# Three sums instead of two for the expert outputs of a decoder layer

## What was changed

The expert outputs go to three sums. On chip there are slot rows of 16 experts in four places and output tiles of 8 experts. The third sum is zeroed with the second at the start. At the end three sums are read: GpSimd adds the second and third (VectorE for batch 0), and VectorE adds the first to that for each batch.

```diff
-YS = 2
+YS = 3
 EU = 16
-XU = 8
+XU = 16
...
+YU = 8
+
+SUM_OF = [s % YS for s in range(EU - 1)] + [1]
+ADDED_LAST = [max(u for u in (*range(s), *range(s - EU, 0)) if SUM_OF[u] == SUM_OF[s]) for s in range(EU)]
...
-        xg = v2s[:, :, :].rearrange("p a n -> p (a n)")[:, 0:XU * ROW].rearrange("p (s n) -> p s n", s=XU)
+        xg = [home[:, :, :].rearrange("p a n -> p (a n)")[:, first * XG * ROW:(first + 1) * XG * ROW].rearrange("p (s n) -> p s n", s=XG)
+              for home, first in ((v2s, 0), (v2s, 1), (v2s, 2), (zT, 0))]
...
+        yo1 = x1T[:, :, :].rearrange("p c (b n) -> p (c b) n", b=2)
+        yos = [yo[:, s, :] for s in range(YU // 2)] + [yo1[:, s, :] for s in range(YU // 2)]
...
-                for dst, src in ((fin, sums[0]), (fin1, sums[1])):
+                for dst, src in ((fin, sums[0]), (fin1, sums[1]), (fin2, sums[2])):
                     sp.dma_start(dst[b], src[rows, :].rearrange("(p t) n -> p t n", p=P)).then_inc(f_in[b], 16)
...
-            for i in range(4):
-                pool.dma_start(sums[1][i * 1024:(i + 1) * 1024, :].rearrange("(a p) n -> p a n", p=P),
-                               zero[:, 0:D].rearrange("p (o n) -> p o n", o=1).to_broadcast([P, 8, D])).then_inc(zero_out, 16)
+            for zeroed in sums[1:]:
+                for i in range(4):
+                    pool.dma_start(zeroed[i * 1024:(i + 1) * 1024, :].rearrange("(a p) n -> p a n", p=P),
+                                   zero[:, 0:D].rearrange("p (o n) -> p o n", o=1).to_broadcast([P, 8, D])).then_inc(zero_out, 16)
...
-                    if s >= YS:
-                        pool.wait_ge(y_add[s - YS], 16 * (r + 1))
+                    last = ADDED_LAST[s]
+                    if last >= 0:
+                        pool.wait_ge(y_add[last], 16 * (r + 1))
...
-                    pool.indirect_dma_start(out=sums[s % YS], out_offset=bass.IndirectOffsetOnAxis(ap=idx_add[:, s:s + 1], axis=0),
-                                            in_=yo[:, s % PU, :], in_offset=None, compute_op=ALU.add).then_inc(y_add[s], 16)
+                    pool.indirect_dma_start(out=sums[SUM_OF[s]], out_offset=bass.IndirectOffsetOnAxis(ap=idx_add[:, s:s + 1], axis=0),
+                                            in_=yos[s % YU], in_offset=None, compute_op=ALU.add).then_inc(y_add[s], 16)
...
-            def total(b):
-                pool.wait_ge(f_in[b], 32)
-                nc.gpsimd.tensor_tensor(fin[b], fin[b], fin1[b], ALU.add).then_inc(f_sum[1], 1)
+            def later_sums(b):
+                pool.wait_ge(f_in[b], 16 * YS)
+                nc.gpsimd.tensor_tensor(fin2[b], fin1[b], fin2[b], ALU.add).then_inc(f_later, 1)
...
-                if s >= PU or not first_turn:
-
-                    v.wait_ge(y_add[(s - PU) % EU], 16 * (r + 1 if s >= PU else r))
+                if s >= YU or not first_turn:
+
+                    v.wait_ge(y_add[(s - YU) % EU], 16 * (r + 1 if s >= YU else r))
...
-                if b % 2 == 0:
-                    v.wait_ge(f_in[b], 32)
-                    nc.vector.tensor_tensor(fin[b], fin[b], fin1[b], ALU.add).then_inc(f_sum[0], 1)
-                v.wait_ge(f_sum[b % 2], b // 2 + 1)
+                if b == 0:
+                    v.wait_ge(f_in[0], 16 * YS)
+                    nc.vector.tensor_tensor(fin2[0], fin1[0], fin2[0], ALU.add).then_inc(f_later0, 1)
+                    v.wait_ge(f_later0, 1)
+                else:
+                    v.wait_ge(f_later, b)
+                nc.vector.tensor_tensor(fin[b], fin[b], fin2[b], ALU.add).then_inc(f_sum, 1)
+                v.wait_ge(f_sum, b + 1)
```

More of the change, by code:

```diff
@@ L354, in build @@
                  k2s[:, 0, :, :], k2s[:, 1, :, :], parts[:, 0, :, :], parts[:, 1, :, :])]
+        fin2 = [home[:, i:i + 2, :].rearrange("p a (b n) -> p (a b) n", b=2)
+                for home in (v2s[:, :, :].rearrange("p a (c n) -> p (a c) n", c=2), zT) for i in range(0, UNITS, 2)]
         mvf = sb("mvf", [P, B, NT, 2])
@@ L431, in build @@
         f_in = [sem(f"f_in{i}") for i in range(B)]
-        f_sum = [sem("f_sum0"), sem("f_sum1")]
+        f_sum = sem("f_sum")
+        f_later = sem("f_later")
+        f_later0 = sem("f_later0")
         f_stat = sem("f_stat")
@@ L648, in load_tokens @@
             def load_tokens(n, s):
-                sp.dma_start(xg[:, s:s + XG, :], slots[0:SLOTS, :].rearrange("(p e) n -> p e n", e=E)[:, bass.ds(n, XG), :]
+                sp.dma_start(xg[s // XG], slots[0:SLOTS, :].rearrange("(p e) n -> p e n", e=E)[:, bass.ds(n, XG), :]
                              ).then_inc(xg_in[s // XG], 16)
@@ L773, in part @@
                     pool.wait_ge(rows_done, at.batch + 1)
-                    pool.wait_ge(zero_out, 16 * (6 + E // 8))
+                    pool.wait_ge(zero_out, 16 * (4 * (YS - 1) + YS + E // 8))
                     alone(pool)
@@ L789, in _ @@
                     part(FIRST, kind, n)
-            for i in range(4):
-                pool.dma_start(sums[1][i * 1024:(i + 1) * 1024, :].rearrange("(a p) n -> p a n", p=P),
-                               zero[:, 0:D].rearrange("p (o n) -> p o n", o=1).to_broadcast([P, 8, D])).then_inc(zero_out, 16)
-            for i in range(2):
+            for zeroed in sums[1:]:
+                for i in range(4):
+                    pool.dma_start(zeroed[i * 1024:(i + 1) * 1024, :].rearrange("(a p) n -> p a n", p=P),
+                                   zero[:, 0:D].rearrange("p (o n) -> p o n", o=1).to_broadcast([P, 8, D])).then_inc(zero_out, 16)
+            for i in range(YS):
                 pool.dma_start(sums[i][TOK:NROW, :], zero[:, 0:D]).then_inc(zero_out, 16)
@@ L808, in add @@
                     pool.wait_ge(e_yo, r * EU + s + 1)
-                    if s >= YS:
-                        pool.wait_ge(y_add[s - YS], 16 * (r + 1))
+                    last = ADDED_LAST[s]
+                    if last >= 0:
+                        pool.wait_ge(y_add[last], 16 * (r + 1))
                     elif not first_turn:
-                        pool.wait_ge(y_add[s - YS], 16 * r)
+                        pool.wait_ge(y_add[last], 16 * r)
                     alone(pool)
-                    pool.indirect_dma_start(out=sums[s % YS], out_offset=bass.IndirectOffsetOnAxis(ap=idx_add[:, s:s + 1], axis=0),
-                                            in_=yo[:, s % PU, :], in_offset=None, compute_op=ALU.add).then_inc(y_add[s], 16)
+                    pool.indirect_dma_start(out=sums[SUM_OF[s]], out_offset=bass.IndirectOffsetOnAxis(ap=idx_add[:, s:s + 1], axis=0),
+                                            in_=yos[s % YU], in_offset=None, compute_op=ALU.add).then_inc(y_add[s], 16)
             add(0, first_turn=True)
@@ L827, in inverse @@
                 nc.gpsimd.tensor_tensor(rstdf[:, b, :], varf[:, b, :], minus_half[:], ALU.pow).then_inc(f_rstd, 1)
-            total(1)
-            for b in range(0, B, 2):
+            for b in range(1, 3):
+                later_sums(b)
+            for b in range(B):
                 inverse(b)
                 if b + 3 < B:
-                    total(b + 3)
-                inverse(b + 1)
+                    later_sums(b + 3)
         @block.tensor
@@ L1070, in tokens @@
                 for c in range(DC):
-                    i = nc.tensor.transpose(bank_of(s)[:, c * P:(c + 1) * P], xg[:, s % XU, c * P:(c + 1) * P], ident[:])
+                    i = nc.tensor.transpose(bank_of(s)[:, c * P:(c + 1) * P], xg[s % XU // XG][:, s % XG, c * P:(c + 1) * P], ident[:])
                 i.then_inc(e_tr, 1)
@@ L1449, in output @@
                 v.wait_ge(e_down, n + 1)
-                if s >= PU or not first_turn:
-                    v.wait_ge(y_add[(s - PU) % EU], 16 * (r + 1 if s >= PU else r))
-                nc.vector.tensor_copy(idx_add[:, s % EU:s % EU + 1], xg[:, slot, ROW - 1:ROW])
-                nc.vector.tensor_scalar(yo[:, s % PU, :], out_of(s)[:, 0:D], xg[:, slot, bass.ds(n + D, 1)], None,
+                if s >= YU or not first_turn:
+                    v.wait_ge(y_add[(s - YU) % EU], 16 * (r + 1 if s >= YU else r))
+                rows_in = xg[slot // XG][:, slot % XG, :]
+                nc.vector.tensor_copy(idx_add[:, s % EU:s % EU + 1], rows_in[:, ROW - 1:ROW])
+                nc.vector.tensor_scalar(yos[s % YU], out_of(s)[:, 0:D], rows_in[:, bass.ds(n + D, 1)], None,
                                         ALU.mult).then_inc(e_yo, 1)
```

## The computation

```python
w, idx = jax.lax.top_k(probs, TOP_K)            # TOP_K = 8 of E = 64
w = (w / jnp.sum(w, axis=-1, keepdims=True)).astype(x.dtype)
...
slot = jnp.minimum(pos, CAPACITY)               # CAPACITY = 128
buf = jnp.zeros((E, CAPACITY + 1, H), x.dtype).at[e_flat, slot].set(x[tok])
gu_e = jnp.einsum('ech,ehf->ecf', buf, expert_gate_up_w)
act = _silu(gu_e[..., :I]) * gu_e[..., I:]
out_e = jnp.einsum('eci,eih->ech', act, expert_down_w)
y = out_e[e_flat, slot] * w_flat[:, None]
y = jnp.where((pos < CAPACITY)[:, None], y, jnp.zeros_like(y))
y = y.reshape(T, TOP_K, H).sum(axis=1)
return (y + shared).reshape(B, S, H)
...
x = _layernorm(x + _L0_ffn_ref(x, ...), axis=-1)
```

## Where the time went without the edit

| | |
|---|---|
| time, median of 3 | 2159.76 us (2158.42 to 2162.62) |
| the profiled execution | 2167.4 us, its span 2165.2 us |
| busy over the span | PE 86%, DVE 59%, ACT 46%, POOL 21% |
| DMA over the span | 169.34 MB, mean 78 GB/s |
| chain that ended last, by engine | PE 71%, DMA 10%, DVE 8%, ACT 4%, POOL 2% |
| the experts, from the first add to the landing of the last | 1920.58 to 2125.23 us |

### Profiler output for the unedited kernel

The page is one execution under the profiler, slowest core; times in us unless marked ns, Lnnn a source line. Parts: engine busy times, 40 slices in busy tenths (PEclk is TensorE's granted clock), DMA queues, the critical chain, the costliest instruction groups (busy, mean ns, idle before and its releaser), DMA issues.

```text
span 2165.2 us, 32683 instructions
## 1 busy us (share of the span) xinstructions
PE 1872.9 (86%) x10400; PEld 1053.2 (49%) x10400; DVE 1271.6 (59%) x2773; ACT 987.0 (46%) x2353; POOL 449.1 (21%) x424
## 2 busy tenths in 40 slices
PE   7879998999999998999899989998999898646670
PEld 3235634564455535554465345634563455445560
DVE  3546674667566656765666657674767564323344
ACT  1437443653466254734573447453744475011123
POOL 1130033001410051005100510033002300444455
PEclk8689999999999999989999999999999999867785
DMA  5139111120212030202030212011211202257767
GB/s 156 40 136 230 41 50 70 35 55 21 88 41 59 1 108 31 57 13 106 23 65 15 86 43 55 25 59 71 44 36 38 80 7 102 74 172 204 204 138 247
DMA packets 72453, 169.34 MB, mean 78 GB/s; under 512 B 14864, under 2 KB 32528, under 8 KB 71632
## 3 DMA queue, kind: packets, MB, share of 16 engines
q1 hardware_dynamic: 47408, 101.62, 15.6%
q0 software_dynamic: 24864, 65.46, 11.0%
HBM read 82.33 MB, written 84.31 MB: 77 GB/s over the span
## 4 chain that ended last, share of the span: by engine, by line
PE 71%; DMA 10%; DVE 8%; issue 5%; ACT 4%; POOL 2%; SPq 0%; DVEq 0%; ACTq 0%; POOLq 0%
PE G L859 32%; DMA sum<-xT,idx_add 9%; PE G L1007 7%; PE T L999 7%; PE T L926 6%; PE S L989 6%; PE S L902 4%; PE S L916 4%; DVE probs L1365 2%; PE G L933 2%; DVE negmax L1359 2%; PE S L980 1%; POOL slots L778 1%; ACT probs L1124 1%; ACT pT L518 1%
## 5 line engine op out<-in xcount | busy, mean ns | idle before, releaser
L1359 DVE TENSOR_REDUCE negmax<-S 128x1 f32<-128x512 f32 x512 | 322.9, 683 | 166.7 <-PE S L902 161.6
L1169 ACT ACTIVATE pT<-S 128x512 f32<-128x512 f32 x512 | 272.1, 601 | 218.6 <-PE S L916 217.3
L778 POOL DMA_INDIRECT slots<-x2s,rows x256 | 246.8, 964 | 319.3 <-DVE rows L1327 243.8
L1124 ACT ACTIVATE probs<-S,negmax 128x128 f32<-128x128 f32 (+3 forms) x512 | 265.2, 526 | 84.5 <-DVE negmax L1239 73.1
L1239 DVE TENSOR_REDUCE negmax<-S 128x2 f32<-128x256 f32 (+3 forms) x256 | 208.6, 820 | 70.8 <-PE S L989 69.0
L755 POOL TENSOR_SCALAR varps<-mv 128x4 f32<-128x4 f32 x16 | 3.6, 227 | 1135.1 <-DVE mv L1261 1135.1
L999 PE MATMUL T<-ident,probs 128*128 128x128 f32 x1280 | 192.1, 281 | 19.3 <-DVE probs L1248 13.1
L859 PE MATMUL G<-wo,zT 128*128 128x256 f32 x768 | 179.5, 392 | 25.4 <-DVE zT L1368 18.6
L518 ACT COPY pT<-T 128x512 f32<-128x512 f32 (+2 forms) x192 | 153.6, 800 | 89.3 <-PE T L999 87.7
L999 PEld LDWEIGHTS T<-ident,probs 128*128 128x128 f32 x1280 | 143.2, 142 | 102.8 <-issue 56.2
L1248 DVE TENSOR_SCALAR probs<-probs,rrow 128x128 f32<-128x128 f32 (+3 forms) x512 | 183.9, 402 | 9.1
(11 more groups left out here) (170 smaller groups left out, 2515.4 us busy)
## 6 DMA issues: line engine op xcount, KB each, us to landing
cross_w<-in_expert_w_dram SPq DMA_DIRECT2D x16, 768.0 KB, 5.9
pT<-in_expert_w_dram SPq DMA_DIRECT2D x16, 768.0 KB, 6.3
slots<-zero POOLq DMA_DIRECT2D x8, 1284.0 KB, 37.4
v2s<-slots SPq DMA_DIRECT2D x16, 642.0 KB, 6.2
q_parts<-q1parts SPq DMA_DIRECT2D x32, 256.0 KB, 3.0
k1st<-k_parts SPq DMA_DIRECT2D x48, 128.0 KB, 4.2
q1st<-q_parts SPq DMA_DIRECT2D x96, 64.0 KB, 4.5
parts<-q_parts SPq DMA_DIRECT2D x96, 64.0 KB, 2.2
```

The source lines that it names most:

```text
L778: pool.indirect_dma_start(out=slots, out_offset=bass.IndirectOffsetOnAxis(ap=rows[:, t * TOPK + j:t * TOPK + j + 1], axis=0), in_=x2s[:, t ...
L1124: nc.scalar.activation(probs[:, n % 3, j, 0:w], s_slot(at, "S2", n)[:, j, 0:w], ACT.Exp, bias=negmax[:, n % 4, j:j + 1], accum_out=rowsum[ ...
L1169: nc.scalar.activation(p1[:, i // 2, 2 * (i % 2) + j, :], s_slot(at, "X", n)[:, j, :], ACT.Exp).then_inc(s_sem(at, "X", n, j), 1)
L1359: nc.vector.tensor_reduce(negmax1[:, g % 2, j, i % 2, i // 2:i // 2 + 1], s_slot(at, "M", n)[:, j, :], AX_X, ALU.max, negate=True).then_in ...
```

## Expected

The prediction took waiting in a ring of adds, output tiles and slot rows to bound the experts, with no engine full. 2159.8 - 43 (experts) + 11 (last stretch) = 2128 us, 8 times in 10 between 2106 and 2150 us.

## Measured

Run time went down by 1.1%.

The changed kernel takes 2141.15 us (median of 4, 2123.77 to 2145.24) against 2160.55 us before; the ratio is 0.9892, its 95% interval 0.9856 to 0.9928. By the two medians it is about 19 us faster, by the ratio about 23 us.

A forecast was written before the change was run, and what follows sets the result against it.

The forecast's parts named there:

- waiting in a ring: Experts, 3.17 us each: two adds in flight at most, VectorE waiting for tiles (71.6 us in 150), TensorE for slot rows (47.2).
- a third add in flight, twice the tiles and earlier slot rows: Experts: the change loosens all three waits, with slot rows a whole turn ahead; 2.5 us an expert, 43 us saved.
- its wait for a tile: VectorE in the experts: waits for an output tile until an add lands, 71.6 us in 150 us; taken as holding them.
- the next limits, TensorE and DMA: Experts after the change: both about 2.1 us an expert, not overlapping perfectly, so 2.5 us an expert and 43 us saved.
- The DMA share of 0.68: Experts, a window of 50 us, some 16 experts: DMA engines busy 0.68 of the time, 2.1 us an expert.
- a limit that the prediction had at 1.5 us: GpSimd in the experts: busy 24.31 us in 50 us, some 16 experts, so 1.5 us an expert.
- each add gets slower as more share the DMA engines: Experts: adds slow when more of them share the DMA engines with the weights; no separate size, within 2.5 us an expert.
- the last stretch pays back 11 us: Last stretch: 4.2 MB more read at 420 GB/s, 10 us, plus VectorE's further add of 1.15 us; together 11 us.
- zeroing the third sum costs 0 to 2 us: Before the experts: zeroing happens long before the sum is needed, under TensorE's work; 0 to 2 us.
- The way to the other side: Experts: DMA engines bind the adds, experts keep about 3.1 us, last stretch costs 11 us, about 2168 us; slower given 0.07.

## Looking back

### Why the prediction came out right, and where it was too high in its gain

**The main cause, shown.** The change makes the experts run in 169.0 us instead of 204.6, because two limits were lifted at once. Two adds in flight, each some 6 us from issue to landing, set one limit; slot rows that were loaded only after four outputs were made set the other, and the two lay close together. With three sums and the slot rows and tiles of before the experts took 198.3 us, with two sums, slot rows of 16 experts and 8 tiles 194.2 us, and with three sums and slot rows of 16 experts, but the 4 output tiles of before, 167.2 us. The last stretch, which reads a third sum, grew from 40.0 to 51.0 us. Between experts and last stretch 24.6 us are won in the profiled executions; the medians say 19 us, the ratio 23 us (0.9892, 0.9856 to 0.9928).

- *That waiting in a ring bound the experts, with no engine full:* right. With the reloads of weights cut to an eighth, the experts of the two-sum kernel still took 167.6 us where those of the three-sum kernel took 143.0.
- *That a third add in flight, twice the tiles and earlier slot rows each loosen it:* right for two of the three. Doubling the tiles brought nothing (167.2 us with four, 169.0 with eight), though VectorE waited 80.3 us for a tile with four and 64.3 us with eight: its wait for a tile, which the prediction took for one that holds the experts, was no limit of its own there. With two sums, an add already waits for the one two before it, so the tile of four before is free by then; with three there is still one tile to spare.
- *That the next limits, TensorE and DMA, stand at 2.1 us an expert, and 2.5 us would be reached, 43 us saved:* this is the step that was mis-sized. The experts took 169.0 / 64 = 2.64 us and saved 35.6 us. The DMA share of 0.68 came from a window of 50 us that ran over into the last turn, where no weights are reloaded. Turn by turn, the kernel before needs 0.78 x 55.98 / 16 = 2.7 us of DMA time for an expert of the first turn and 0.57 x 40.93 / 16 = 1.5 us for one of the last. After the change the DMA engines were busy for 120 of the 135.6 us of the first three turns, 2.5 us an expert instead of 2.1, and all the time (0.99) in the first, which also brought loads for later turns. And the ring of adds had not gone: of the 46 us that GpSimd was idle between adds in these turns, beyond 0.30 us at each, 39 ended within 0.9 us of the landing of the add before on the same sum, as all of 74 us did in the kernel before. In the last turn it is GpSimd that holds the pace, at 1.86 us an add, a limit that the prediction had at 1.5 us.
- *That each add gets slower as more share the DMA engines:* right. The median in the first turn went from 6.5 to 8.0 us, against 3.8 us where no weights move, and the mean over the three turns with reloads from 5.9 to 6.6 us. The Trainium skill, "DMA: Bandwidth & Descriptors", section "Queues, rings and completion order", says that each DMA engine takes turns between the queues that have work for it, a packet at a time. The trace agrees with that as far as it goes: an add of the changed kernel issued at 1991.24 us landed 8.4 us later, and a load of 642 KB issued at 1992.38 us landed 7.1 us later, both at about 1999.5 us, so neither waited for the other to end. That the turns are taken packet by packet no run here shows.
- *That the last stretch pays back 11 us:* right, 11.1 us by the trace; with the third sum left unread it was back at 38.9 us. Once under way the reads ran at 419 to 420 GB/s, so 4.2 MB are 10 us. The same page of the Trainium skill, section "Bandwidth", has a measured transfer of 16 MB from device memory, issued from GpSimd, at 425 GB/s; this trace, with the reads issued from SyncE, agrees within 2%.
- *That zeroing the third sum costs 0 to 2 us:* not isolated by a run. In eight profiled executions the first add came at 1920.6 to 1927.2 us with two sums (three of them) and at 1910.6 to 1930.1 us with three (five): no cost shows within that spread.
- *The way to the other side, a third add that only stretches each:* the stretch was real, 0.7 us in the mean over the turns with reloads, but an expert still went from 3.2 to 2.64 us, as three adds share the longer time.

The forecast was 2128 us, the time 2141. The experts account for 7 us of it. The other 6 us lie within what executions of one kernel differ by: 19 of the kernel before, timed beside the experiments, ran from 2150.2 to 2174.4 us, and the one whose trace gives the 204.6 us took 2167.4 us, 7 us above the median. So the traces show somewhat more gain than the times do.

### What to carry to other kernels

Where several rings hold a stretch at nearly the same pace, lifting one of them alone shows almost nothing; here each half gave 6 and 10 us and both gave 36, so a change that widens one ring should be tried together with the next. Take the floor of the next limit from windows cut at the stages that differ, here turns with and without weight reloads, and not from a round window across them. And count what more partial sums cost at the end: every further sum is read once at the full rate of the DMA engines.

### What the runs showed of the hardware

In none of the eight traces did GpSimd issue two indirect adds less than 1.86 us apart: 1.56 us of busy time and 0.30 us up to the next one. In the four with three sums and slot rows of 16 experts it kept that pace for 14 adds in a row. An add of 128 rows of 1 KB landed 3.7 to 3.8 us after its issue began (medians of the last turn, without weight reloads), and up to 9.4 us after it beside weight reloads.

In the first turn of experts TensorE was granted 0.76 of full speed before, at 35.16 us busy of 55.98, and 1.00 (2.4 GHz) after, at 37.07 us of 45.70. The busy share of a turn alone does not order the clock: it was 0.75 at 35.53 us of 54.39 in the second turn before, and 0.79 at 12.44 us of 33.43 in the last turn after.
